# Attention blocks: unnormalised probabilities, an output scaled by a row of inverse sums, and transposed quarters one slot later

**Trace summary.** The page is one execution under the profiler, slowest core; times in us unless marked ns, Lnnn a source line. Parts: engine busy times, 40 slices in busy tenths (PEclk is TensorE's granted clock), DMA queues, the critical chain, the costliest instruction groups (busy, mean ns, idle before and its releaser), DMA issues.

```text
span 286.2 us, 4100 instructions; the slowest of 8 cores (273.0 to 286.2 us)
## 1 busy us (share of the span) xinstructions
PE 274.4 (96%) x1337; PEld 232.5 (81%) x1337; DVE 220.3 (77%) x463; ACT 195.4 (68%) x318; POOL 158.9 (56%) x173
## 2 busy tenths in 40 slices
PE   7999999999999399999999999999999999998895
PEld 7888888888888278888888888888888888886783
DVE  2899978688878379688887789868996598766563
ACT  1459877788674578668967678758886688556441
POOL 3559505236895077952889348971789517742200
PEclk9999999999999868888888888888888888888699
DMA  6600000000599404991179601992159911896110
GB/s 158 209 3 0 0 3 0 0 1 2 167 194 168 61 6 142 219 202 21 73 192 208 116 2 77 256 230 55 46 175 271 144 73 73 219 193 105 73 39 37
DMA packets 58149, 30.16 MB, mean 105 GB/s; under 512 B 50960, under 2 KB 54544, under 8 KB 58128
## 3 DMA queue, kind: packets, MB, share of 16 engines
q1 hardware_dynamic: 58128, 29.90, 46.4%
HBM read 2.63 MB, written 14.68 MB: 60 GB/s over the span
## 4 chain that ended last, share of the span: by engine, by line
PE 83%; DMA 6%; DVE 4%; ACT 2%; SPq 2%; issue 2%; POOL 1%; POOLq 0%; ACTq 0%; DVEq 0%
PE ps_out L869 11%; PE ps_trans L979 10%; PE ps_out L871 10%; PE ps_out L870 10%; PE ps_scores L953 9%; PE ps_scores L954 9%; PE ps_scores L956 9%; PE ps_front L914 4%; DMA planes<-halves 4%; PE ps_scores L842 2%; DMA moved<-planes 2%; SPq L501 2%; DVE ps_scores L1238 1%; PE ps_front L871 1%; PE ps_front L870 1%
## 5 line engine op out<-in xcount | busy, mean ns | idle before, releaser
L1238 DVE CUSTOM_DVE_ANT_0 ps_scores<-ps_scores,row_term 128x1024 f32<-128x1024 f32 x62 | 76.2, 1229 | 22.4 <-PE ps_scores L956 21.2
L584 POOL TENSOR_SCALAR probs<-probs,inv_sum 128x1024 f32<-128x1024 f32 x58 | 65.9, 1139 | 47.8 <-DVE inv_sum L1246 46.3
L765 ACT ACTIVATE probs<-ps_scores,neg_max 128x1024 f32<-128x1024 f32 x62 | 69.3, 1118 | 14.3 <-DVE neg_max L1238 13.7
L736 ACT ACTIVATE probs_t_high<-ps_trans 128x512 fp32r<-128x512 f32 x74 | 40.3, 595 | 44.5 <-PE ps_trans L979 42.9
L869 PE MATMUL ps_out<-probs_t_high,v_high 128*128 128x512 f32 x128 | 58.4, 456 | 6.5 <-DVE probs_t_low L1266 6.5
L871 PE MATMUL ps_out<-probs_t_high,v_low 128*128 128x512 f32 x128 | 54.3, 425 | 0.0
L870 PE MATMUL ps_out<-probs_t_low,v_high 128*128 128x512 f32 x128 | 54.3, 424 | 0.0
L953 PE MATMUL ps_scores<-hn_s_high,g_high 128*128 128x512 f32 x122 | 53.6, 439 | 0.0
L954 PE MATMUL ps_scores<-hn_s_low,g_high 128*128 128x512 f32 x122 | 51.4, 421 | 0.0
L1254 DVE TENSOR_TENSOR probs_t_low<-ps_trans,probs_t_high 128x512 fp32r<-128x512 f32 x74 | 47.5, 684 | 3.1 <-ACT probs_t_high L736 3.1
L597 POOL COPY halves<-probs 128x2048 uint16<-128x2048 uint16 (+1 forms) x30 | 46.1, 1549 | 1.5
(11 more groups left out here) (147 smaller groups left out, 338.1 us busy)
## 6 DMA issues: line engine op xcount, KB each, us to landing
planes<-halves SPq DMA_DIRECT2D x18, 512.0 KB, 3.9
planes<-halves SPq DMA_DIRECT2D x12, 256.0 KB, 3.9
image<-in_x SPq DMA_DIRECT2D x3, 512.0 KB, 8.2
out<-image SPq DMA_DIRECT2D x3, 512.0 KB, 2.6
image<-in_x SPq DMA_DIRECT2D x2, 256.0 KB, 3.4
w_raw<-in_weights SPq DMA_DIRECT2D x4, 128.0 KB, 5.4
out<-image SPq DMA_DIRECT2D x2, 256.0 KB, 2.0
moved<-planes SPq DMA_TRANSPOSE x30, 5.4
```

What stands on the lines that cost most here:

```text
L584: pool.tensor_scalar(probs[parity][:, tile, :], probs[parity][:, tile, :], inv_sum[parity][:, tile:tile + 1], 1.0, ALU.mult, ALU.mult) \
L765: act.activation(probs[parity][:, tile, :], scores_banks(a, tile)[:, :], ACT.Exp, scale=-1.0, bias=neg_max[parity][:, tile:tile + 1], accu ...
L1238: dve.tensor_tensor_reduce(out=banks[:, :], in0=banks[:, :], in1=row_term[parity][:, tile:tile + 1].broadcast_to([P, N]), scale=-1.0, scal ...
```

**Old kernel.**

| | before |
|---|---|
| time, median of 2 runs | 293.24 us |
| profiled execution: its own time | 288.11 us |
| profiled execution: span of the slowest core (core 1) | 286.2 us |
| spans of all 8 cores | 273.0 to 286.2 us |
| granted TensorE clock, cores 0 and 1 / cores 2 to 7 | 0.89, 0.88 / 0.975 to 0.987 |
| TensorE busy (core 1) | 274.4 us, 96% |
| VectorE busy | 220.3 us, 77% |
| ScalarE busy | 195.4 us, 68% |
| GpSimd busy | 158.9 us, 56% |
| DMA, core 1 | 30.16 MB in 58149 packets |

**Task.**

```python
def block(x, gn_w, gn_b, wq, bq, wk, bk, wv, bv, wo, bo, GROUPS):
    B, C, H, W = x.shape                                   # 32, 128, 32, 32
    hn = group_norm(x, gn_w, gn_b)
    q = conv1x1(hn, wq, bq).reshape(B, C, H * W)
    k = conv1x1(hn, wk, bk).reshape(B, C, H * W)
    v = conv1x1(hn, wv, bv).reshape(B, C, H * W)
    attn = jnp.einsum('bci,bcj->bij', q, k) * C ** -0.5
    attn = jax.nn.softmax(attn, axis=-1)
    o = jnp.einsum('bcj,bij->bci', v, attn).reshape(B, C, H, W)
    return x + conv1x1(o, wo, bo)
```

**Modification.** The probabilities stay unnormalised. The eight inverse sums of a tile row are made at once when a step has ended, written to DRAM, and read back as one row of 1024 numbers spread over 128 partitions (`scale`). VectorE multiplies `ps_out` by that row into `scaled`, and GpSimd adds this to the image, to which it has added the output bias earlier; the last image is added by VectorE. GpSimd's and ScalarE's scaling of the probabilities is gone, and the halves are made from the exponentials. The DMA transposes write their words back in place, into `probs`, and the buffer `moved` is gone; there are four buffers of halves. The quarters of step 1 are moved by DMA too. Transposes, splits and products of a step come one slot later, and in the last step a third buffer is used for the transposed quarters in turn. Cut to its core:

```diff
-MOVED_FROM = 2
+MOVED_FROM = 1
...
+PLANES = 4
...
     if a == 1:
-        return (0, slot + 2) if slot < 6 else (1, 0) if slot == 7 else None
-    return (a - 1, slot + 1) if slot < 7 else (a, 0) if a < STEPS else None
+        return (0, slot + 2) if slot < 6 else None
+    return a - 1, slot
 def product_in(a, slot):
     if a == 1:
         return (0, slot + 1) if slot < 7 else None
-    return a - 1, slot
+    if slot == 0:
+        return (a - 2, 7) if a > 2 else None
+    return a - 1, slot - 1
...
-        halves = [sb(f"halves{i}", [P, 2, N], U16) for i in (0, 1)]
-        moved = sb("moved", [P, TILES, HALF])
+        halves = [sb(f"halves{i}", [P, 2, N], U16) for i in range(PLANES)]
+        inverses = nc.dram_tensor("inverses", [STEPS, TILES, P], F32, kind="Internal").ap()
+        scale = [sb(f"scale{i}", [P, N]) for i in (0, 1)]
+        scaled = [sb(f"scaled{i}", [P, HALF]) for i in (0, 1)]
...
+        def turned(b, quarter):
+            return (*probs_t, g[0])[quarter % 3] if b == STEPS - 1 else probs_t[quarter % 2]
+        def product_before_turned(b, quarter):
+            if b < STEPS - 1 or quarter < 2:
+                return turn(b, quarter) - 1
+            return turn(b, quarter) - 2
+        def moved_quarter(b, quarter):
+            return probs[b % 2][:, 0:MOVED, 2 * quarter * P:(2 * quarter + 2) * P].rearrange("p t (k q) -> p k t q", k=2)
+        def by_keys(buffer):
+            return buffer.rearrange("p (k t q) -> p k t q", k=2, t=MOVED)
         images = x.rearrange("b c h w -> b c (h w)")
...
-                    sp.dma_start(planes[n][:, :, keys], halves[n % 2][:, :, keys]) \
-                        .then_inc(last_part_written if i else halves_written[n % 2], 16)
+                    sp.dma_start(planes[n][:, :, keys], halves[n % PLANES][:, :, keys]) \
+                        .then_inc(last_part_written if i else halves_written[n % PLANES], 16)
...
             def fetch_transposed(b, tile, i=0):
                 if i:
                     sp.wait_ge(last_part_written, 16 * (b - MOVED_FROM + 1))
                 else:
-                    sp.wait_ge(halves_written[n % 2], 16 * (n // 2 + 1))
-                if tile == 0 and b > MOVED_FROM:
-                    sp.wait_ge(trans_emptied, 2 * turn(b - 1, 3) + 2)
-                sp.dma_start_transpose(moved[:, keys.start // P:keys.stop // P, tile * P:(tile + 1) * P].bitcast(U16),
+                    sp.wait_ge(halves_written[n % PLANES], 16 * (n // PLANES + 1))
+                sp.dma_start_transpose(probs[b % 2][:, tile, keys].bitcast(U16).rearrange("p (k q) -> p k q", q=2 * P),
                                        planes[n].rearrange("p h k -> (p h) k")[:, keys]) \
-                    .then_inc(last_part_ready if i else moved_ready, 16)
+                    .then_inc(last_part_ready[b % 2] if i else moved_ready[b % 2], 16)
+            def write_inverses(b):
+                sp.wait_ge(inv_sum_ready, b + 1)
+                sp.dma_start(inverses[b].rearrange("t p -> p t"), inv_sum[b % 2][:, :],
+                             allow_slow_non_contiguous=True) \
+                    .then_inc(inverses_written[b % 2], 16)
+            def spread_inverses(b):
+                sp.wait_ge(inverses_written[b % 2], 16 * (b // 2 + 1))
+                wait(sp, out_scaled, 2 * (b - 1))
+                sp.dma_start(scale[b % 2][:, :],
+                             inverses[b:b + 1].rearrange("b t p -> b (t p)").broadcast_to([P, N])) \
+                    .then_inc(scale_loaded[b % 2], 16)
             for b in range(MOVED_FROM, STEPS):
+                write_inverses(b - 1)
+                write_halves(b, 0)
+                spread_inverses(b - 1)
+                write_halves(b, 1)
+                fetch_transposed(b, 0)
+                write_halves(b, 2)
                 if b >= IMAGES + 2:
                     store(b - IMAGES - 2)
-                write_halves(b, 0)
-                for tile in range(1, MOVED):
-                    write_halves(b, tile)
-                    fetch_transposed(b, tile - 1)
-                fetch_transposed(b, MOVED - 1)
-                fetch_transposed(b, MOVED - 1, 1)
+                fetch_transposed(b, 1)
+                write_halves(b, 3)
+                fetch_transposed(b, 2)
+                fetch_transposed(b, 3)
+                fetch_transposed(b, 3, 1)
+            write_inverses(STEPS - 1)
+            spread_inverses(STEPS - 1)
             store(IMAGES - 2)
             for half in range(2):
                 part = slice(half * HALF, (half + 1) * HALF)
-                sp.wait_ge(out_done, 2 * STEPS - 1 + half)
+                sp.wait_ge(last_done, half + 1)
                 sp.dma_start(results[IMAGES - 1][:, part], image[IMAGES - 1][:, part]).then_inc(result_stored, 16)
...
-            def divide(n, parity, tile):
-                pool.wait_ge(inv_sum_ready, n + 1)
-                pool.sem_inc(pool_passed, 1)
-                pool.tensor_scalar(probs[parity][:, tile, :], probs[parity][:, tile, :],
...
             def halve(b, tile):
                 n = moved_tile(b, tile)
-                pool.wait_ge(pool_divided, divided(tile + 1, b)[1])
-                wait(pool, halves_written[n % 2], 16 * (n // 2))
-                if tile == 1:
+                pool.wait_ge(exp_done, TILES * b + tile + 1)
...
+            def biased(f):
+                block = f // IMAGES
+                if f < 2:
+                    pool.wait_ge(first_hn_ready, 2)
+                    pool.wait_ge(hn_high_ready, 2)
+                else:
+                    pool.wait_ge(hn_high_ready, 2 * f)
+                pool.wait_ge(setup_dve, SETUP_DVE * (block + 1))
+                pool.tensor_scalar(works[f].source[:, :], works[f].source[:, :], b_out[block][:, :], 1.0, ALU.add,
+                                   ALU.mult).then_inc(image_biased, 1)
+            def output(half, b):
+                source, part = works[b].source, slice(half * HALF, (half + 1) * HALF)
+                pool.wait_ge(image_biased, b + 1)
+                pool.wait_ge(out_scaled, 2 * b + half + 1)
+                pool.tensor_tensor(source[:, part], scaled[half][:, :], source[:, part], ALU.add).then_inc(out_done, 1)
...
                     return
-                statistics()
-                if a > 2:
-                    divide(8 * a - 1, 1 - parity, 7)
                 if now:
+                    if after:
+                        group_squares(a + 1, after.block)
+                        group_variances(a + 1, after.block)
+                    if a > 2:
+                        output(1, a - 2)
+                    if after:
+                        reciprocal_of_scattered(a + 1)
                     for tile in range(MOVED):
-                        divide(8 * a + tile, parity, tile)
                         halve(a, tile)
-                        if after and tile == 0:
-                            reciprocal_of_scattered(a + 1)
                     normalise()
-                    for tile in range(MOVED, TILES - 1):
-                        divide(8 * a + tile, parity, tile)
+                    if a + 1 < STEPS - 1:
+                        biased(a + 1)
+                    output(0, a - 1)
+                    return
+                output(1, a - 2)
             pipeline(opening, step)
...
             def high_moved(b, quarter):
-                wait(act, pv_done, turn(b, quarter) - 1)
-                act.wait_ge(moved_ready, 16 * moved_tile(b, MOVED))
+                wait(act, pv_done, product_before_turned(b, quarter))
+                if quarter == 0:
+                    act.wait_ge(moved_ready[b % 2], 16 * MOVED * (same_parity_before(b) + 1))
                 if quarter == 2:
-                    act.wait_ge(last_part_ready, 16 * (b - MOVED_FROM + 1))
-                source = moved[:, 2 * quarter:2 * quarter + 2, :].rearrange("p t q -> p (t q)")
-                act.activation(probs_t[quarter % 2][HIGH][:, :], source, ACT.Copy).then_inc(trans_high, 2)
+                    act.wait_ge(last_part_ready[b % 2], 16 * (same_parity_before(b) + 1))
+                act.activation(by_keys(turned(b, quarter)[HIGH][:, :]), moved_quarter(b, quarter), ACT.Copy) \
+                    .then_inc(trans_high, 2)
                 if b < STEPS - 1:
-                    act.wait_ge(trans_emptied, 2 * turn(b, quarter))
-                    act.activation(ps_trans[:, :], source, ACT.Copy).then_inc(moved_copied, 1)
+                    act.wait_ge(trans_emptied, emptied_through(b, quarter) - 2)
+                    act.activation(by_keys(ps_trans[:, :]), moved_quarter(b, quarter), ACT.Copy) \
+                        .then_inc(moved_copied, 1)
...
+                if tile == 0:
+                    wait(act, inv_sum_ready, a - 1)
                 act.activation(probs[parity][:, tile, :], scores_banks(a, tile)[:, :], ACT.Exp, scale=-1.0,
                                bias=neg_max[parity][:, tile:tile + 1],
```

(159 more changed lines are left out.)

34 lines of the change are left out of this document (8 added, 26 removed).

**Forecast.** The prediction took TensorE to bound the kernel, busy throughout 120 to 154 us at clock 0.81. Its terms, 6.6 + 3.2 + 4 - 0.7 = 13 us, took 293.2 us to about 280 us, range 270 to 288 us.

**Effect.** Change in run time: +31.1%.

The changed kernel takes 373.57 us (median of 11 runs, 371.56 to 375.2), the kernel before, run beside it, 288.1 us (median of 10). The ratio is 1.3105, with a 95% interval of 1.3011 to 1.32: 31% slower, where 280 us had been forecast. The comparison leaves out the runs in which a die was disturbed; medians are of all runs.

A forecast was written before the change was run, and what follows sets the result against it.

The forecast's parts named there:

- the inverse sums have about 20 us to be spread: In each step, the trip of the inverse sums through DRAM was claimed to fit a window of about 20 us.
- The rival named: In-order DMA queue waits some 2 us in six steps, clock falls early: about 294 us; within 2% 0.12, slower 0.05.
- The first term: Stall of the first moved quarters at 90 to 100 us and slow matmuls until about 105.2 us: 6.6 us back.
- TensorE's 32 transposes fewer: Step 1's quarters 0 to 3 go by DMA, taking 32 transposes off TensorE: nearer 4 us gained.
- a faster end: Start of the tail: waits and slow matmuls after 265.72 us give back 3.2 us; a second VectorE pass costs 0.7 us.

**Why the prediction was wrong.**

It forecast 280 us, 13 us less, and put the chance of a slower kernel at 0.05. The kernel takes 373.57 us, 31% more. One step made the miss; others were mis-sized.

**The step that failed: "the inverse sums have about 20 us to be spread".** It set a time window against DMAs whose duration no row of before held, and took a 4 KB write for short. From the issue of that write to the first multiplication that needs the row, 24.8 to 29.4 us pass, and TensorE waits. The main cause of the outcome is the write. It carries the 128 x 8 inverse sums to DRAM transposed, as 1024 single words, in which neighbouring addresses come from different partitions. The first one is issued at 31.79 us, and what waits for its landing is issued at 48.74 us. Written in 128 runs of 32 bytes, with the same two DMAs at the same places in the queue, it lands in 1.4 us, the multiplication at 81.42 us waits for nothing, and the kernel takes 282.27 us. Three more kernels kept the 1024 single words, and had the row read from elsewhere, so that no transfer waited for them: with the words 64 bytes apart in DRAM, 292.0 us; with the words going to SBUF, 291.12 us; side by side in DRAM, 361.67 us. So single words side by side in DRAM are the cause, and not their number, the two dependent DMAs, or, but for some 12 us, the wait.

**How 4 KB become 90 us.** The packets of the words take 0.7 us, but until the words have landed the DMA engines get little else out. With nothing waiting for the words, and 1.5 MB of other transfers issued behind them, packets for 12 GB/s start from 38 to 48 us; with the words 64 bytes apart it is 197 GB/s. All transfers of the kernel share these engines. Packet time is 70.6% of 371.4 us, 262 us, in the changed kernel, and 62.7% of 281.6 us, 177 us, with the write in runs: 85 us more for eight writes, 10.7 us each. (It is not the loss one for one: with the words 64 bytes apart it is 69.7% of 291.6 us, 203 us, in a kernel only 10 us slower.) Planes land after 10.8 us rather than 4.3 us, the spread after 12.6 rather than 5.8 us; VectorE stands at the scaling of `ps_out`, TensorE waits 72.5 us for it, and a step takes 41 to 44 us rather than 30.5 to 30.9 us.

TensorE's clock adds to it. Between the slowest cores of the two kernels, 371.4 and 281.6 us, TensorE's idle time grows by 65 us, from 30.1 to 95.1 us, and its busy time by 25 us, from 251.5 to 276.3 us, for the same 1305 matmuls, at a mean granted clock of 0.885 instead of 0.976. In the first standstill the clock fell from 1.00 to 0.50, the 1.2 GHz level, with TensorE at rest, and was still 0.50 from 48.70 to 53.00 us with TensorE at work. What held the engines in that first standstill, from 41.27 to 46.97 us, is open: it is ahead of the first scaling, and the profile names no transfer.

The Trainium skill states, in "DMA: Bandwidth & Descriptors", section "Rules for kernel authors", that a strided last dimension is lowered to one descriptor per element. The packets agree: 76,948 with words and 69,780 with runs, 7,168 fewer, which is 8 x (1024 - 128). The same page of the Trainium skill says, in "Specifications", that transfers under 512 B make the DMA do a read-modify-write; no run here shows that step. By that rule words 64 bytes apart, and runs of 32 bytes, would pay like words side by side, and the 70 us between words apart and side by side show that how they lie counts for most of it.

**The rival named.** It had the small inverse writes and the broadcast ahead of the fetches in the in-order queue, with a wait of some 2 us in each step, and a clock that falls early since TensorE never waits: about 294 us. It named the right transfers, but the wait in the queue is the small part, 12 us of the 91 us between words side by side and runs; most is what the words do to the DMA engines. In all a step grows by 5 to 14 us. The clock did fall in the changed kernel, to 0.864 to 0.893 on all cores, but there TensorE often waits; with both DMAs of the inverse sums left out, and TensorE 93% busy, all cores of the profiled execution had 0.994 to 1.0.

**The gain of the rest.** Forecast 13 us; with both DMAs of the inverse sums left out the kernel takes 275.75 us, 2% under the kernel before (ratio 0.98, interval 0.9734 to 0.9866), some 6 us. The direction holds, the size was read from one core. The first term, 6.6 us for a stall at 90 to 100 us and the slow matmuls after it, came from core 1, the slowest; there TensorE was busy 5.57 of 10 us. Core 2 of the same profile in the same stretch:

```profile
90.00:100.00 10.00, 9.24 (x44) 7.23 (x43) 8.11 (x19) 8.03 (x12) 3.81 (x8) 1.00 0.26 41
```

Only 0.76 us are lost there, and 0.6 to 2.6 us on cores 2 to 7. Also, the 293.24 us that it subtracted from was the median of 2 runs; 19 later runs of the same kernel had 285.31 us. What is left, TensorE's 32 transposes fewer and a faster end (core 2 of before has a clock of 0.84 from 240 to 262 us, core 0 without the two DMAs 1.00), is of the size measured; the parts were not run apart.

**What was not in the sum.** The spread reads one row 128 times, 512 KB in each step. It alone takes the kernel from 275.75 to 281.31 us. So a trip with a well laid out write (282.27 us) gives back what the rest gained: ratio 0.9994. And that kernel gives the columns each other's factors: a kernel that brings the sums into the right order without single words side by side, and has their time, was not run.

**What to carry to other kernels.**

A DMA is priced by how its pieces lie in the target, not by its bytes: before a transpose of a few KB is left to a DMA's access pattern, look whether it makes single words that land side by side in DRAM, and whether each partition can write its own run. When a change adds a DMA of a kind that the trace before has none of, its duration is unknown, and neither a window for it nor a small chance of a loss is earned. Take the terms of a sum from several cores of a profile: a stall that the slowest core shows in full may be nearly absent on the others.

**What the runs showed of the hardware.**

- The packets of 1024 single words written side by side to DRAM from 128 partitions take 0.7 us, and what waits for their landing is issued 9.8 to 18.8 us after the write (17 us the first time). 64 bytes apart the landing takes 2.9 to 6.5 us, into SBUF 2.3 to 4.2 us, and as 128 runs of 32 bytes 1.4 us in the median and 3.5 us at most.
- Until they land, other transfers behind them, which do not touch the same tensor, nearly stop: with 1.5 MB issued, packets for 12 GB/s start in 10 us, against 197 GB/s with the words 64 bytes apart. Whether 32 bytes, 64 bytes or a larger unit decides was not tried, nor single words side by side from one partition, nor whether the eight cores, which do this nearly together, add to it.
- TensorE can be 93% busy at a granted clock of 1.0 (2.4 GHz) over the whole span, in the kernel with both DMAs left out. In the profiled execution of the kernel before, two cores had 0.88 and 0.89 and six 0.975 to 0.987, with the same program. What decides was not tried.
